# A fused two-layer block: projections and rotation of the 16-wide attention moved into the gated layer

**Trace summary.** The page is one execution under the profiler, slowest core; times in us unless marked ns, Lnnn a source line. Parts: engine busy times, 40 slices in busy tenths (PEclk is TensorE's granted clock), DMA queues, the critical chain, the costliest instruction groups (busy, mean ns, idle before and its releaser), DMA issues.

```text
span 1895.7 us, 32708 instructions
## 1 busy us (share of the span) xinstructions
PE 1699.4 (90%) x10642; PEld 1199.8 (63%) x10642; DVE 1257.0 (66%) x3897; ACT 1079.1 (57%) x2876; POOL 1016.9 (54%) x1288
## 2 busy tenths in 40 slices
PE   7997999688888899999999999999999965999994
PEld 3665788433333477777777777777777754555552
DVE  5677444368888788887888888887788749222222
ACT  5443433346676667776767667776676721444441
POOL 7996000033232156666666566656666604688883
PEclk9999999669999999999999999999999967999997
DMA  5000000000010010000000000000000063455556
GB/s 169 1 2 1 17 1 1 0 1 1 1 45 17 1 56 18 18 10 18 18 18 10 18 18 18 10 18 18 18 10 10 1 222 136 74 82 84 84 83 174
DMA packets 80948, 71.16 MB, mean 38 GB/s; under 512 B 26384, under 2 KB 77712, under 8 KB 80784
## 3 DMA queue, kind: packets, MB, share of 16 engines
q1 hardware_dynamic: 65424, 48.09, 8.0%
q0 software_dynamic: 15360, 20.98, 7.1%
HBM read 49.92 MB, written 19.14 MB: 36 GB/s over the span
## 4 chain that ended last, share of the span: by engine, by line
PE 49%; DVE 23%; ACT 14%; issue 8%; POOL 4%; DMA 1%; SPq 0%; POOLq 0%; DVEq 0%; ACTq 0%
PE banks L1992 4%; PE banks L2004 4%; DVE wide_x L1200 4%; PE banks L1976 4%; PE banks L2214 4%; PE banks L2013 3%; PE banks L2126 3%; DVE con L1229 2%; ACT wide_q L1577 2%; PE banks L1808 2%; DVE wugT L1173 2%; POOL wdT L828 2%; PE banks L2043 2%; ACT wdT L1585 2%; PE banks L2113 2%
## 5 line engine op out<-in xcount | busy, mean ns | idle before, releaser
L1976 PE MATMUL banks<-wide_k,wide_q 128*128 128x512 f32 (+3 forms) x1024 | 289.1, 364 | 3.9 <-DVE con L1173 3.3
L752 POOL TENSOR_TENSOR wugT<-wugT,con 128x512 f32<-128x512 f32 (+1 forms) x256 | 233.0, 935 | 5.2 <-DVE con L1145 5.1
L1585 ACT ACTIVATE wugT<-wugT,con 128x512 f32<-128x512 f32 (+1 forms) x256 | 170.3, 666 | 107.5 <-DVE con L1173 106.7
L763 POOL TENSOR_TENSOR attn<-attn 128x320 f32<-128x320 f32 x128 | 112.1, 875 | 177.4 <-DVE attn L1133 177.4
L1173 DVE CUSTOM_DVE_ANT_0 wugT<-banks,wide_mask 128x512 f32<-128x512 f32 (+1 forms) x256 | 157.0, 614 | 62.3 <-PE banks L1976 60.6
L1976 PEld LDWEIGHTS banks<-wide_k,wide_q 128*128 128x128 f32 x1024 | 165.0, 189 | 46.8 <-issue 26.5
L1229 DVE TENSOR_REDUCE con<-banks 128x1 f32<-128x512 f32 x256 | 163.5, 680 | 40.1 <-PE banks L2073 39.7
L2004 PE MATMUL banks<-attn_turned,attn 128*64 128x256 f32 x1280 | 173.2, 392 | 0.0
L1411 DVE TENSOR_TENSOR late<-late,banks 128x256 f32<-128x256 f32 x80 | 33.7, 421 | 194.7 <-ACT late L1727 181.1
L1200 DVE TENSOR_TENSOR wide_x<-attn,wide_x 128x256 fp32r<-128x256 f32 (+1 forms) x256 | 144.1, 601 | 27.0 <-ACT wide_x L1617 27.0
L2214 PE MATMUL banks<-w,late 128*128 x320 | 156.1, 610 | 2.5 <-ACT late L1717 1.8
(11 more groups left out here) (319 smaller groups left out, 4337.8 us busy)
## 6 DMA issues: line engine op xcount, KB each, us to landing
w_stage<-in_L_ffn_wq_dram SPq DMA_DIRECT2D x32, 256.0 KB, 2.5
w<-in_L_ffn_w_dram SPq DMA_DIRECT2D x32, 256.0 KB, 5.6
late<-in_L_ffn_w_dram SPq DMA_DIRECT2D x16, 256.0 KB, 6.1
x<-in_L_attn_x_dram SPq DMA_DIRECT2D x4, 512.0 KB, 8.1
w_stage<-in_L_ffn_wk_dram SPq DMA_DIRECT2D x32, 64.0 KB, 2.5
w_stage<-in_L_ffn_wv_dram SPq DMA_DIRECT2D x32, 64.0 KB, 2.4
wo_sb<-in_L_ffn_wo_dram SPq DMA_DIRECT2D x1, 2048.0 KB, 8.1
y_rows<-x SPq DMA_DIRECT2D x1, 2048.0 KB, 7.7
```

The source lines that it names most:

```text
L752: nc.gpsimd.tensor_tensor(p, p, rinv[:, m:m + 1].to_broadcast([P, n]), ALU.mult).then_inc(at.sem["norm"], 1)
L1585: nc.scalar.activation(at.prob(m)[:, 0:n], at.prob(m)[:, 0:n], ACT.Exp, bias=negmax[:, m:m + 1], scale=-1.0, accum_out=rowsum[:, m:m + 1]) ...
L1976: ins = nc.tensor.matmul(sbank[:, 0:keys], wide_q[:, side, i, qcols], wide_k[side][:, w, 0:keys], start=(w == 0), stop=(w == 1))
```

**Old kernel.**

| What | Value |
|---|---|
| median time of 3 runs | 1894.68 us (1893.2 to 1900.1) |
| time of the profiled execution | 1897.49 us |
| its span | 1895.7 us |
| TensorE matmul busy | 1699.4 us (90%) |
| VectorE busy | 1257.0 us (66%) |
| ScalarE busy | 1079.1 us (57%) |
| GpSimd busy | 1016.9 us (54%) |
| mean granted clock of TensorE | 0.954 of full |

**Reference program.**

```python
def reference(...):
    x = L0_attn_x                                     # (4, 512, 256)
    x = x + _L0_attn_ref(_layernorm(x), ...)          # linear attention
    x = x + _L0_ffn_ref(_layernorm(x), ...)           # gated layer, 1024 wide
    x = x + _L1_attn_ref(_layernorm(x), Wq, Wk, Wv, Wo)
    x = x + _L1_ffn_ref(_layernorm(x), ...)           # 64-wide attention, then 16 experts
    return x

def _L1_attn_ref(x, Wq, Wk, Wv, Wo):                  # 16 query heads, 4 key/value heads, 16 wide
    q = jnp.einsum('bsh,oh->bso', x, Wq)...           # and k, v: together 384 columns
    q = q * cos + _rotate_half(q) * sin               # rotation; k the same
    scores = jnp.einsum('bhqd,bhkd->bhqk', q, k) * scaling
    attn = jax.nn.softmax(scores, axis=-1)
    out = jnp.einsum('bhqk,bhkd->bhqd', attn, v)
    return jnp.einsum('bsh,oh->bso', out, Wo)
```

**Change tried.** The first two sequences are projected by side jobs of the gated layer (kind "nq"): behind chunks 0 to 3 of its third sequence the four tiles of sequence 0, behind those of its fourth sequence the tiles of sequence 1. GpSimd rotates sequence 0 and copies its values there. The buffers of projections, rotations and values move to memory that is free during the gated layer, the projections' for two sequences. What is left of sequence 0 behind the gated layer, spreading and turning, starts at slot -26 (the slots began at -38 before) with 3 slots to a tile and alternates between two PSUM banks. The normalisation and turn of the last sequence's rows move into these slots. The fill of `n_x` is split in halves, and loads of weights of the next layer start later.

```diff
@@ -210,6 +210,8 @@
                 return [("w", 0, IC + 2 * k), ("w", 0, IC + 2 * k + 1)]
+            if b >= 2 and k < TB:
+                return [("nq", b - 2, k)]
             if b + 1 < B and k in (5, 6):
@@ -267,10 +269,13 @@
         region = Region(second.enter_context(nc.sbuf_tensor("attn1", [P, 4 * (QKV + 320) + 2 * (320 + S + S + S) + 4 * S], F32)))
-        n_qkv = region.take(TB, QKV)
-        n_t1 = region.take(TB, 320)
-        n_t2 = region.take(2, 320)
-        n_v = region.take(2, TB, KV16 * 32).rearrange("p u t (g d) -> p u t g d", g=KV16)
+        region.at = 4480
+        ahead = Region(late.tensor)
+        n_qkv = ahead.take(2, TB, QKV)
+        n_t1 = ahead.take(TB, 320)
+        n_t2 = ahead.take(2, 320)
+        n_v = ahead.take(2, TB, KV16 * 32).rearrange("p u t (g d) -> p u t g d", g=KV16)
+        assert ahead.at <= DC * G64 * QKV
         n_o = region.take(2, S)
@@ -376,23 +381,24 @@
 
-        SETS, LEAD, FIRST_SLOT, END_SLOT = 4 * B, 12, -38, 32 * B + 5
+        SETS, LEAD, FIRST_SLOT, END_SLOT = 4 * B, 12, -26, 32 * B + 5
 
...
 
-        FIRST_AT = {"qkv": 0, "rope": 1, "parts": 3, "values": 3, "turn": 6}
+        FIRST_AT = {"parts": 0, "turn": 2}
+        LAST_ROWS = FIRST_SLOT + 5
         LATER_AT = {"qkv": (-47, -44, -39, -36), "rope": (-46, -43, -38, -35), "parts": (-35, -33, -27, -24),
...
             for t in range(TB):
-                if slot == FIRST_SLOT + 5 * t + FIRST_AT[stage]:
+                if stage in FIRST_AT and slot == FIRST_SLOT + 3 * t + FIRST_AT[stage]:
                     return 0, t
-            for n in range(1, B):
+            for n in range(1 if stage != "qkv" else 2, B):
                 for t in range(TB):
@@ -405,6 +411,10 @@
             return None
+
+        def turn_bank(n, t, i):
+
+            return N_MBANK if n or (3 * t + i) % 2 == 0 else N_OBANK
 
@@ -545,7 +555,7 @@
                 [P, 20, hi - lo])
-            src, u1, u2 = (a.rearrange("p (h d) -> p h d", d=HD16) for a in (n_qkv[:, t, 0:320], n_t1[:, t, :], n_t2[:, t % 2, :]))
+            src, u1, u2 = (a.rearrange("p (h d) -> p h d", d=HD16) for a in (n_qkv[:, n % 2, t, 0:320], n_t1[:, t, :], n_t2[:, t % 2, :]))
             half = HD16 // 2
@@ -563,9 +573,9 @@
                 eng.wait_ge(n1["pv"], 16 * (n - 1))
-            eng.wait_ge(n1["fill"], 5)
+            eng.wait_ge(n1["fill"], 1)
             ops.tensor_copy(n_v[:, n % 2, t, :, 0:HD16],
-                            n_qkv[:, t, 320:384].rearrange("p (g d) -> p g d", g=KV16)).then_inc(n1["v"], 1)
+                            n_qkv[:, n % 2, t, 320:384].rearrange("p (g d) -> p g d", g=KV16)).then_inc(n1["v"], 1)
 
@@ -650,10 +660,12 @@
 
+            sync.wait_ge(n1["qkv"], B * TB)
+            sync.dma_start(wo_sb[:], wo.rearrange("(k p) d -> p k d", p=P)).then_inc(ld_l1, 16)
+            for ready in ("v", "hi", "lo"):
+                sync.wait_ge(n1[ready], B * TB)
             load_group(0)
             load_group(1)
-            sync.wait_ge(n1["qkv"], B * TB)
-            sync.dma_start(wo_sb[:], wo.rearrange("(k p) d -> p k d", p=P)).then_inc(ld_l1, 16)
             for n in (2, 3):
@@ -769,14 +781,18 @@
 
+            pool.wait_ge(f0["y"], 2)
+            nc.gpsimd.memset(n_v, 1.0).then_inc(n1["fill"], 1)
+            for t in range(TB):
+                narrow_rope(pool, nc.gpsimd, 0, t)
+                narrow_values(pool, nc.gpsimd, 0, t)
             pool.wait_ge(f0["y"], 2 * B)
-            nc.gpsimd.memset(n_x.bitcast(F32), 0.0).then_inc(n1["fill"], 1)
-            nc.gpsimd.memset(n_mx.bitcast(F32), 0.0).then_inc(n1["fill"], 1)
-            nc.gpsimd.memset(n_v, 1.0).then_inc(n1["fill"], 1)
-            pool.wait_ge(n1["fill"], 3)
             for h in range(2):
+                nc.gpsimd.memset(n_x[:, h].bitcast(F32), 0.0).then_inc(n1["fill"], 1)
+                pool.wait_ge(n1["fill"], 2 * h + 2)
                 nc.gpsimd.memset(n_x[:, h, 8:10, :].bitcast(F32).rearrange("p k (e z) -> p k e z", e=2)[:, :, :, 48:50],
                                  1.0).then_inc(n1["fill"], 1)
+            nc.gpsimd.memset(n_mx.bitcast(F32), 0.0).then_inc(n1["fill"], 1)
             for slot in range(FIRST_SLOT, END_SLOT):
@@ -1112,13 +1128,10 @@
             statistics(B - 1)
-            normalised(B - 1, 2)
             nc.vector.memset(wide_mask[:, 0:S - P], 0.0)
...
             vch.inc(nc.vector.tensor_copy(ident_r[:], ident))
-            low_parts([("nx", B - 1, 0)])
-            v.wait_ge(xn_all, 3 * NT)
             def rope(at, n, t, v_dst):
@@ -1232,7 +1245,7 @@
                         v.wait_ge(n1["max"], 16 * s + 16)
-                        v.wait_ge(n1["fill"], 5)
+                        v.wait_ge(n1["fill"], 6)
                         if s >= 1:
@@ -1252,13 +1265,13 @@
                         nc.vector.transpose(n_onT[:, n % 2, j, :], n_on[:, s // 2 % 2, :]).then_inc(n1["onT"], 1)
-                    at = prepared_at("rope", slot)
-                    if at and at[0] == 0:
-                        narrow_rope(v, nc.vector, *at)
                     at = prepared_at("parts", slot)
...
                         narrow_rest(v, nc.vector, *at)
-                        narrow_values(v, nc.vector, *at)
+                    if slot == LAST_ROWS:
+                        normalised(B - 1, 2)
+                    if slot == LAST_ROWS + 2:
+                        low_parts([("nx", B - 1, 0)])
                     if slot in NORMS:
@@ -1492,6 +1505,9 @@
                         nc.scalar.activation(x_hi[b % 2][:, i, :], at, ACT.Copy).then_inc(f0["x_hi"], 1)
+                    elif kind == "nq":
+                        act.wait_ge(n1["qkv"], TB * b + i + 1)
+                        nc.scalar.activation(n_qkv[:, b % 2, i, :], at[:, 0:QKV], ACT.Copy).then_inc(n1["q_sb"], 1)
                     elif kind == "nx" and i == 1:
@@ -1553,8 +1569,6 @@
                 high_of_glu(b * IC + IC - 1)
-            norm_root(B - 1, 2)
-            lin_side([("nx", B - 1, 1)])
             def turned_h(b, c, at):
@@ -1636,7 +1650,7 @@
                         act.wait_ge(n1["sum"], m + 1)
-                        act.wait_ge(n1["fill"], 5)
+                        act.wait_ge(n1["fill"], 5 if m else 3)
                         if m >= 2:
@@ -1652,7 +1666,7 @@
                             count = 4 if i else 2
-                            nc.scalar.activation(tiles, bank[N_MBANK][:, 0:count * P].rearrange("p (k n) -> p k n", k=count), ACT.Copy,
+                            nc.scalar.activation(tiles, bank[turn_bank(n, t, i)][:, 0:count * P].rearrange("p (k n) -> p k n", k=count), ACT.Copy,
                                                  scale=HD16 ** -0.5 if i else 1.0).then_inc(n1["turned"], 1)
@@ -1662,7 +1676,11 @@
                             act.wait_ge(n1["v"], m - TB + 1)
-                        nc.scalar.activation(n_qkv[:, t, :], bank[N_MBANK][:, 0:QKV], ACT.Copy).then_inc(n1["q_sb"], 1)
+                        nc.scalar.activation(n_qkv[:, n % 2, t, :], bank[N_MBANK][:, 0:QKV], ACT.Copy).then_inc(n1["q_sb"], 1)
+                    if slot == LAST_ROWS - 1:
+                        norm_root(B - 1, 2)
+                    if slot == LAST_ROWS + 2:
+                        lin_side([("nx", B - 1, 1)])
                     if slot in ROOTS:
@@ -1799,6 +1817,16 @@
                             emptied[n] = n1[("xT_dve", "xT_act")[i]], b + 1
+                    elif kind == "nq":
+                        if i == 0:
+                            pe.wait_ge(n1["xT_dve"], b + 1)
+                            pe.wait_ge(n1["xT_act"], b + 1)
+                        for c in range(DC):
+                            cols = slice(S * b + P * i, S * b + P * i + P)
+                            ins = nc.tensor.matmul(at[:, 0:QKV], narrow_xT[:, c, cols], wqkv1T[:, c, :],
+                                                   start=(c == 0), stop=(c == DC - 1))
+                        ins.then_inc(n1["qkv"], 1)
+                        emptied[n] = n1["q_sb"], TB * b + i + 1
                     else:
@@ -1937,9 +1965,6 @@
             pe.wait_ge(f0["y"], 2 * B)
-            lin_side([("nx", B - 1, 0), ("nx", B - 1, 1)])
-            for half in ("xT_dve", "xT_act"):
-                pe.wait_ge(n1[half], B)
             def turn_h(b, c, at):
@@ -2097,17 +2122,24 @@
                             pe.wait_ge(n1["lo"], TB * n + t + 1)
-                            pe.wait_ge(*emptied)
+                            if n:
+                                pe.wait_ge(*emptied)
+                            elif 3 * t + i >= 2:
+                                pe.wait_ge(n1["turned"], 3 * t + i - 1)
                             for h, tile in enumerate(range(4 * (i - 1), 4 * i) if i else (8, 9)):
-                                ins = nc.tensor.transpose(bank[N_MBANK][:, P * h:P * h + P].bitcast(F32R), n_x[:, t % 2, tile, :],
```

(9 more changed lines are left out.)

**Outcome.** Faster: a run takes 0.92% less time than it did.

| | before | after |
|---|---|---|
| median of 4 runs | 1897.39 us (1893.2 to 1900.2) | 1881.76 us (1877.15 to 1882.86) |
| ratio to before, 95% interval | | 0.9908 [0.9888, 0.9927] |
| span of the profiled execution | 1895.7 us | 1881.0 us |
| TensorE matmul busy | 1699.4 us | 1689.6 us |
| VectorE, ScalarE, GpSimd busy | 1257.0, 1079.1, 1016.9 us | 1251.6, 1078.4, 1030.1 us |

A forecast was written before the change was run, and what follows sets the result against it. The prediction took the gated layer as bound by TensorE and the stretch behind it by a serial chain. Its terms, +9.5 - 20 - 5 = -15.5 us, gave 1879 us, range 1868 to 1889.

The forecast's parts named there:

- +9.5 us in the gated layer: Gated layer: eight added projections, 12.5 us in all, less about 3 us of filled waits, lengthen it by about 9.5 us.
- -20 us from the layer's end to the first score: Serial chain behind the gated layer: 21 us from layer to first score in place of 40.9, so 20 us less.
- -5 us in the lead-in: First score to slot 0, 22.7 us: four slow-clock projections (11.6 us) fall away, partly hidden behind VectorE's maxima; about 5 us won.
- projection and rotation leave the chain: Behind the gated layer: only ScalarE's spreading and three copies stay, some 2.6 us a tile, 10.5 us for four tiles.
- one figure of 21 us: Layer to first score: 10.5 us for four tiles, plus the last sequence's normalisation in the same lists and handovers, estimated together.
- hold up the lists in which it now stands: Behind the layer: the last sequence's normalisation, 8 us before, now stands in the same ordered lists and holds them up.
- eight projections at 1.56 us, 12.5 us: Gated layer: the change adds eight projections of 1.56 us each at full speed, 12.5 us in all.
- 3 us of TensorE's waits: Gated layer: of TensorE's 6.6 us in four waits for VectorE's product, extra work fills about 3 us of two.
- The strongest counter-argument: Layer pays all 12.5 us, first score still 32 us behind it, lead-in wins nothing: about 1898 us; chance of slower 0.05.

**Why the prediction was right in its time and only half right in its reasons.**

The prediction was 1879 us, 15.5 us off the 1894.68 us that it set out from; measured were 1881.76 us and 15.6 us off 1897.39 us. Its sum was +9.5 us in the gated layer, -20 us from the layer's end to the first score, and -5 us in the lead-in, from there to slot 0. In the profiles these are +7.8, -22.4 and -3.3 us; the whole span fell by 14.7 us, because that execution also reached the layer 4.4 us later, in a part that the change does not touch. That the gains agree to 0.1 us is in part luck: the three stretches come to -17.9 us, each term is off by 1.7 to 2.4 us, and the lead-in's error goes against the other two.

**What made the kernel faster.** The serial chain between the gated layer and the first score of the 16-wide attention fell from 40.9 to 18.6 us. Moved work and two side parts share the gain. With the two side parts alone, normalisation of the last sequence in the slots and a second bank for the turns, and nothing moved into the layer, the chain was 28.9 us and the kernel took 1890.01 us, 0.9957 [0.9946, 0.9969] of the time before. Adding the move took the chain to 18.6 us and the lead-in from 22.6 to 19.4 us, lengthened the layer by 7.3 us, and gave 1881.76 us, 0.9908 [0.9888, 0.9927]. Counted in this order, the side parts bring 12.0 of the 22.4 us of the chain and about half of the gain in time. Counted from the other end they bring less: the changed kernel lost 3.6 us of chain and 4.0 us of time with one bank again, and 1.2 and 1.1 us with the normalisation ahead of the slots again. If these two add, the move alone would have taken some 17.5 us off the chain; that is an estimate, since no kernel had the move without the side parts.

**The step that was wrong in its reason.** The prediction wrote that projection and rotation leave the chain, and estimated what stays as one figure of 21 us, with the normalisation's new place inside it and without a price. It did not name the second bank. The size came out near (22.4 for 20), but the second bank alone took 6.7 us off the chain of the kernel before, and the normalisation's place alone 4.8. Some of the 4.8 may be TensorE's clock: two projections then followed directly on the layer and took 1.56 us each in place of 2.90 and 2.93.

**The normalisation.** The prediction said that it would hold up the lists in which it now stands. That was right: with it put back ahead of the slots, the changed kernel's chain was 19.8 us and its time 1882.9 us, only 1.2 and 1.1 us more, the latter within the intervals. Ahead of the slots it costs 5.8 us before the first spreading; between them it costs 4.5 us of the four tiles. There TensorE waits 3.24 us for the normalised rows, and part of that wait is for a table load of 1.28 us on ScalarE, ahead of the root. The page "ScalarE activation tables: per-element evaluation and per-set limits" of the Trainium skill, section "What a function is on this engine", states that two functions in different sets are one load of 1283 ns apart, and the trace agrees with 1.28 us. Ahead of the slots that load ran at 341.52 us, inside the layer, and ScalarE then waited 12.34 us for the root's operand at 355.14; in the slots it is part of the chain.

**The layer.** The prediction charged eight projections at 1.56 us, 12.5 us, less 3 us of TensorE's waits that they fill. The term was the right one and too large, 9.5 for 7.8 us. A projection by itself took 1.56 us, but among its neighbours in the layer it overlaps with them: in one case it runs from 279.08 to 280.53 us, and the next product starts at 280.07. So it costs less than that: from the start of the product before it, at 278.84, to the start of the second product behind it, at 280.60, are 1.76 us, and the same two steps without a projection take 0.47 us (280.60 to 281.07). A projection thus delays the stream by 1.3 us; all eight show the same, and together they are 10.4 us. The 3 us of filled waits were met: waits for VectorE's product fell from 6.6 us in four to 3.7 in two, and with the projections of one sequence alone in the layer they were 5.1 us in three. 10.4 less 2.9 is 7.5; the mean of three kernels with eight projections, 159.7 us, less that of four without, 152.2 us, is 7.5 as well.

**The lead-in.** Predicted were 5 us for four projections that no longer stand among the first scores, measured 3.3. A likely reason shows in the rows of the kernel after, VectorE and TensorE in turn:

```profile
379.22 0.80 PE L2098 MATMUL banks<-narrow_k,narrow_q 64*128 64x512 f32 x2 [0.79 <-DVE con L1242]
380.06 1.29 DVE L1242 TENSOR_REDUCE con<-banks 128x1 f32<-128x512 f32 x2 [0.29 <-PE banks L2098]
380.81 0.79 PE L2098 MATMUL banks<-narrow_k,narrow_q 64*128 64x512 f32 x2 [0.79 <-DVE con L1242]
381.64 1.29 DVE L1242 TENSOR_REDUCE con<-banks 128x1 f32<-128x512 f32 x2 [0.29 <-PE banks L2098]
```

A pair of maxima takes 1.29 us and comes every 1.58 us, since VectorE waits 0.29 us for the pair of scores; nine of the twelve pairs ahead of slot 0 show this wait, 2.6 us in all. The scores take 0.80 us at a granted clock of 0.50, the 1.2 GHz level, which was that of the whole lead-in (stretch and its length in us, busy us of PE, PEld, DVE, ACT and POOL, granted clock, DMA share, GB/s):

```profile
376.00:396.00 20.00, 11.41 (x34) 5.08 (x36) 16.39 (x28) 3.09 (x10) 4.68 (x8) 0.50 0.00 1
```

In the kernel before, the clock was 1.00 for part of the lead-in (399.4 to 401.8 us). There a pair of scores took 0.50 us, and VectorE ran four maxima in 2.58 us without a wait between:

```profile
399.33 2.58 DVE L1229 TENSOR_REDUCE con<-banks 128x1 f32<-128x512 f32 x4 [2.30 <-PE banks L2073]
400.08 0.50 PE L2073 MATMUL banks<-narrow_k,narrow_q 64*128 64x512 f32 x2 [0.79 <-DVE con L1229]
```

No run held the clock up through the changed kernel's lead-in, so that this is what was missing stays argued. TensorE had come there from the turns, with 8.75 us busy in the 18 us before. The Trainium skill ("TensorE: Matmul & The Clock Gate", section "What's actually happening") calls the throttled level the default that activity releases; the rows agree in that the same engine ran at 1.00 in the full stream of the layer, and at 0.50 here with 11.41 of 20 us busy.

**The strongest counter-argument** of the prediction, a first score still 32 us behind the layer and about 1898 us, needed the normalisation to hold up the turns for long. In the changed kernel it costs about the same in either place, within 1.2 us.

**Left open.** The change projects two sequences inside the layer. With the projections of the second one put back among the slots, the kernel took 1882.78 us, 0.9919 [0.9903, 0.9936] of before, against 0.9908 [0.9888, 0.9927]. So this half of the move is worth little, and its sign is not settled. The rotation on GpSimd was not taken apart from the projections of its sequence, nor the fill of `n_x` in halves from the move. The latter may matter: the first spreading in the changed kernel waits for the first half's fill alone and starts 1.5 us behind the layer, while in the kernel before all of GpSimd's fills ended 4.5 us behind it (349.76 us). Up to 3 us of what is counted as the move's could be the split's, by estimate.

**What to carry to other kernels.**

When a change shortens a serial hand-over between two stages, price each part of it on the chain by itself, and from both ends, since parts overlap: here a second PSUM bank for the turns took 6.7 us off a 40.9 us chain at no cost to the stage before, but was worth only 3.6 us once the projections had left the chain. The moved projections took 10.4 us off it on top of the side parts, and 3.2 us off the lead-in, and paid 7.3 us for that in a stage where TensorE was full. Work put into a full stream costs what it delays the stream by (1.3 us here), less the waits that it fills, and not its duration by itself (1.56 us). Before a small serial job is moved into another engine's ordered list, look at what stands in that list with it: a table load that was hidden in a wait becomes part of the chain.

**What the runs showed of the hardware beyond what was expected.**

A projection that follows directly on the gated layer still ran at full clock: with the normalisation moved alone it took 1.56 us at 349.69 and again at 351.83, at a granted clock of 1.00 (first row, in the same columns as the stretch of the lead-in). In the kernel before, TensorE first waited 5.95 us for the normalised rows, and the same projection took 2.90 us at 353.20, at a granted clock of 0.50 (second and third rows).

```profile
349.60:353.40 3.80, 3.12 (x8) 1.36 (x8) 3.61 (x15) 0.49 (x1) 3.70 (x3) 1.00 0.00 0
```

```profile
350.48 1.94 PE L1795 MATMUL banks<-con,xn 128*128 128x128 f32 x8 [5.95 <-DVE xn L883]
```

```profile
353.00:359.00 6.00, 5.22 (x8) 2.35 (x8) 1.45 (x4) 1.26 (x6) 0.00 (x0) 0.50 0.00 0
```

So here the idle wait cost twice: once in itself, and once in what ran behind it at half clock.

The same part of the program, ahead of the change, took 193.1 to 198.0 us in eight profiled executions, a spread a third as large as the whole gain; a stretch must be compared by its own start and end, not by the span.
